# Setup stage of a fused two-block window-attention kernel: how its tables, vectors and input are loaded, and where the next stage's buffers are made

**Profile.** One profiled execution on the slowest core, in us unless ns is written; L12 is line 12 of the kernel. 1 busy time (PEld: TensorE's weight loads), 2 busy tenths in 40 slices (PEclk: granted clock), 3 DMA queues, 4 the chain that ended last, 5 costly groups with the idle time before them and its releaser, 6 DMA issues. The chain is left out here.

```text
span 4828.8 us, 121617 instructions
## 1 busy us (share of the span) xinstructions
PE 4531.3 (94%) x46974; PEld 3154.3 (65%) x46974; DVE 4075.5 (84%) x6656; ACT 3786.0 (78%) x6727; POOL 1294.6 (27%) x968
## 2 busy tenths in 40 slices
PE   2899999996999999999999999999999999999934
PEld 1577777774666666666666666666666666666623
DVE  5688888884988899899989889998898898898923
ACT  0577777774888888888888888888888888888844
POOL 0455555552222122122212222221222122122100
PEclk7899999997999999999999999999999999999976
DMA  7566666662222222222222222222222222222168
GB/s 235 138 162 160 163 162 161 162 155 72 68 70 69 64 70 72 70 68 69 71 66 69 72 70 65 71 70 69 71 69 69 66 69 73 69 67 71 52 288 362
DMA packets 501725, 499.98 MB, mean 104 GB/s; under 512 B 283612, under 2 KB 402472, under 8 KB 498472
## 3 DMA queue, kind: packets, MB, share of 16 engines
q1 hardware_dynamic: 483752, 438.19, 34.0%
q10 hardware_dynamic: 16400, 28.38, 1.6%
q0 software_dynamic: 1008, 25.69, 1.3%
HBM read 208.21 MB, written 78.27 MB: 59 GB/s over the span
## 5 line engine op out<-in xcount | busy, mean ns | idle before, releaser
L1203 DVE CUSTOM_DVE_ANT_0 g_probs<-g_s_ps,gbias 128x1024 f32<-128x1024 f32 x1568 | 1903.4, 1214 | 28.8 <-PE g_s_ps L1058 26.4
L1141 ACT ACTIVATE g_probs<-g_probs,row_min 128x1024 f32<-128x1024 f32 x1568 | 1796.6, 1146 | 18.9 <-DVE row_min L1203 17.9
L1038 PEld LDWEIGHTS g_t_ps<-ident,g_probs 128*128 128x128 f32 x12544 | 1401.9, 141 | 419.6 <-issue 289.3
L1038 PE MATMUL g_t_ps<-ident,g_probs 128*128 128x128 f32 x12544 | 1672.4, 276 | 0.4 <-ACT g_probs L1141 0.2
L1192 DVE COPY g_probs_t<-g_t_ps 128x512 f32<-128x512 f32 x1568 | 1076.8, 687 | 336.8 <-PE g_t_ps L1038 333.9
L1132 ACT ACTIVATE g_probs_t<-g_t_ps 128x512 f32<-128x512 f32 x1568 | 933.5, 595 | 461.0 <-PE g_t_ps L1038 458.2
L1058 PE MATMUL g_s_ps<-g_kstack,g_qstack 128*128 128x512 f16 x3136 | 934.3, 380 | 15.2 <-DMA g_qstack<-g_ql 14.6
L1081 PE MATMUL g_o_ps<-g_probs_t,g_vals 128*32 128x256 f32 x12544 | 838.8, 385 | 0.4 <-DVE g_probs_t L1192 0.4
L1081 PEld LDWEIGHTS g_o_ps<-g_probs_t,g_vals 128*32 128x32 f32 x12544 | 327.9, 109 | 466.0 <-issue 268.4
L1254 POOL TENSOR_SCALAR fin<-g_y,out_b_g 128x512 f32<-128x512 f32 x98 | 153.5, 1566 | 807.9 <-issue 791.0
L1058 PEld LDWEIGHTS g_s_ps<-g_kstack,g_qstack 128*128 128x128 f16 x3136 | 306.9, 98 | 34.7 <-DMA g_qstack<-g_ql 14.9
(11 more groups left out here) (149 smaller groups left out, 5557.5 us busy)
## 6 DMA issues: line engine op xcount, KB each, us to landing
stack<-parts SPq DMA_DIRECT2D x1024, 98.0 KB, 2.3
chunk<-in_x SPq DMA_DIRECT2D x49, 512.0 KB, 8.2
strip<-in_x SPq DMA_DIRECT2D x32, 784.0 KB, 7.4
net<-done_strip SPq DMA_DIRECT2D x32, 784.0 KB, 4.4
tokens<-net SPq DMA_DIRECT2D x196, 128.0 KB, 2.8
g_kstack<-g_kh SPq DMA_DIRECT2D x392, 64.0 KB, 2.0
g_kstack<-g_kl SPq DMA_DIRECT2D x392, 64.0 KB, 2.0
g_qstack<-g_qh SPq DMA_DIRECT2D x392, 64.0 KB, 2.0
```

The costliest lines, as they stand in the source:

```text
L1038: mm = t.transpose(t_ps[:, k, m * P:(m + 1) * P], probs[:, u % BUFS, at:at + P], c["ident"][:, :])
L1141: a.activation(of, of, ACT.Exp, bias=row_min[:, u % BUFS:u % BUFS + 1], scale=-1.0, accum_out=row_sum[:, v % 2, u:u + 1]).then_inc(exp_don ...
L1203: v_.tensor_tensor_reduce(probs[:, s % BUFS, :], s_ps[:, b, :], c["gbias"][:, h, at:at + GW, :].rearrange("p r c -> p (r c)"), 1.0, 3.0e38 ...
```

**Timings so far.**

| what | value |
|---|---|
| kernel before, median of 3 runs | 4829.82 us |
| profiled execution, its own time | 4830.43 us |
| profiled execution, span | 4828.8 us |
| mean granted TensorE clock | 0.97 of full speed |
| PE / DVE / ACT / POOL busy, share of the span | 94% / 84% / 78% / 27% |
| DMA moved | 499.98 MB, mean 104 GB/s |

**Reference program.**

```python
# x: (1, 128, 224, 224) float32
x = x + L0(_gn(x))                    # _gn: group norm, 32 groups of 4 channels, over the whole image
# L0: two transformer blocks
net = window_partition(x, 7, 7)       # 1024 windows of 49 tokens, 128 channels
net = tblock(net, b_...)              # "b": block windows
net = window_partition(net, 32, 32)   # 49 windows of 1024 tokens
net = tblock(net, g_...)              # "g": grid windows
def tblock(x, ...):
    net = mha(x, ...) + x             # 4 heads of 32, softmax(q k * sqrt(32) + bias[rel_idx])
    net = layernorm(net, ln_g, ln_b)
    return (net @ fc1_w.T + fc1_b) @ fc2_w.T + fc2_b + net
```

**Modification.** Both bias tables are loaded with one long contiguous run for each partition (3938 elements for "g", 4 x 163 for "b") in place of many runs of 32 or 7 elements, and the wanted rows are picked out by the access pattern of the matmul; they are loaded first on ScalarE's queue, and the "g" table of the four heads now lies on 128 partitions. TensorE turns the "g" table before it folds the weights, through four PSUM banks in place of two. The ten short vectors are loaded by GpSimd's queue. The input loads are unrolled; the weight folding on VectorE lies at chunks 34, 37 and 41 in place of chunk 21. The block stage's `strip`, `xn`, `stack`, `vals` and `probs` are made ahead of setup; setup's GpSimd clears them and setup's SyncE loads the first strip into them.

```diff
+BRUN = (BREL - 1) * BREL + BW
...
+GRUN = GREL * (GREL - 1) + GW
...
-        with ExitStack() as own:
-            setup_stage(nc, own, x_flat, w, kept)
-        with ExitStack() as own:
-            block_stage(nc, own, x_flat, net_flat, kept)
+        with ExitStack() as early:
+            first = block_buffers(nc, early)
+            with ExitStack() as own:
+                setup_stage(nc, own, x_flat, w, kept, first)
+            with ExitStack() as own:
+                block_stage(nc, own, x_flat, net_flat, kept, first)
...
+def block_buffers(nc, early):
...
+    wide = STRIP + PAD - BT
+    return dict(strip=sb("strip", [P, STRIP]), xn=sb("xn", [P, 2, wide]),
+                stack=[sb(f"stack{h}", [P, 2, NH, STRIP // 2 + PAD - BT], F16) for h in range(2)],
+                vals=sb("vals", [P, 2, UPS, WPU * 2 * 2 * HD]), probs=sb("probs", [P, 2, PPU, NH, PAD]),
+                x_in=early.enter_context(nc.semaphore("b_x_in")), zeroed=early.enter_context(nc.semaphore("b_zeroed")))
+
+
+def setup_stage(nc, own, x_flat, w, c, first):
...
-    gbias_in = sb("gbias_in", [GW, NH, GREL, GW])
-    bbias_in = sb("bbias_in", [P, NH, BT])
-    flip_g, flip_b = sb("flip_g", [GW, GW]), sb("flip_b", [P, P])
+    gbias_in = sb("gbias_in", [P, GRUN])
+    bbias_in = sb("bbias_in", [BW, NH, BRUN])
+    flip_g, flip_b = sb("flip_g", [P, GW]), sb("flip_b", [BW, BW, 2, PAD])
...
     pe = sem("setup_pe")
     act = sem("setup_act")
-    n_loads = 0
-    groups = NCHUNK // CHUNKS_IN
-
     with nc.Block() as block:
         @block.sync
         def _(sp):
-            def load_chunk(i, b):
-
-                sp.dma_start(chunk[:, b, :], x_flat[:, bass.ds((i * CHUNKS_IN + b) * CHUNK, CHUNK)]
-                             ).then_inc(chunk_in[b], 16)
-
-            for b in range(CHUNKS_IN):
-                load_chunk(0, b)
-            with sp.Fori(1, groups) as i:
-                for b in range(CHUNKS_IN):
-                    sp.wait_ge(chunk_used, (i - 1) * CHUNKS_IN + b + 1)
-                    load_chunk(i, b)
+            for i in range(NCHUNK):
+                b = i % CHUNKS_IN
+                if i >= CHUNKS_IN:
+                    sp.wait_ge(chunk_used, i - CHUNKS_IN + 1)
+                sp.dma_start(chunk[:, b, :], x_flat[:, i * CHUNK:(i + 1) * CHUNK]).then_inc(chunk_in[b], 16)
+            sp.dma_start(first["strip"][:, :], x_flat[:, 0:STRIP]).then_inc(first["x_in"], 16)
         @block.scalar
         def _(eng):
             nc.scalar.preload_act_table_set("natural_log_exp_and_others")
+
+            table = w["g_table"]
+            for h in range(NH):
+                src = bass.AP(table.tensor, h * GREL * GREL, [[1, GW], [1, GRUN]])
+                eng.dma_start(gbias_in[GW * h:GW * (h + 1), :], src).then_inc(gbias_loaded, 16)
+
+            src = bass.AP(w["b_table"].tensor, 0, [[1, BW], [BREL * BREL, NH], [1, BRUN]])
+            eng.dma_start(bbias_in[:, :, :], src).then_inc(bbias_loaded, 16)
             n = 0
             for p in "bg":
...
                     (c["proj_t"][p][:, :], w[p + "_proj_t"]),
                     (fc1[p][:, :, :], w[p + "_fc1_w"].rearrange("(t p) c -> p t c", p=P)),
                     (fc2_t[p][:, :, :], w[p + "_fc2_t"].rearrange("(t p) c -> p t c", p=P)),
-                    (c["proj_b"][p][:, :], w[p + "_proj_b"]),
-                    (vecs[p][:, 0:1], w[p + "_ln_g"]),
-                    (vecs[p][:, 1:2], w[p + "_ln_b"]),
-                    (vecs[p][:, 2:3], w[p + "_fc2_b"]),
-                    (vecs[p][:, 3:3 + ET], w[p + "_fc1_b"]),
                 ):
                     eng.dma_start(dst, src).then_inc(loaded, 16)
                     n += 1
             assert n == N_LOADS
-            table = w["g_table"]
-            for h in range(NH):
-                src = bass.AP(table.tensor, h * GREL * GREL, [[1, GW], [GREL, GREL], [1, GW]])
-                eng.dma_start(gbias_in[:, h, :, :], src).then_inc(bias_loaded, 16)
-
-            eng.wait_ge(bias_zero, 1)
-            table = w["b_table"]
-            for par in range(2):
-                for i in range(BW):
-                    for h in range(NH):
-                        src = bass.AP(table.tensor, h * BREL * BREL + (BW - 1 - i) * BREL,
-                                      [[1, BW], [BREL, BW], [1, BW]])
-                        dst = bbias_in[PAD * par + BW * i:PAD * par + BW * (i + 1), h, :]
-                        eng.dma_start(dst.rearrange("p (a b) -> p a b", a=BW), src).then_inc(bias_loaded, 16)
-
             for n in range(BIAS_PIECES):
-                h, e = n // (GSPAN // PIECE_ROWS), n % (GSPAN // PIECE_ROWS) * PIECE_ROWS
+                h, e = n % NH, n // NH * PIECE_ROWS
                 eng.wait_ge(reordered, n + 1)
-                eng.activation(gbias[:, h, e:e + PIECE_ROWS, :], ps[:, n % 2, 0:PIECE_ROWS * GW],
+                eng.activation(gbias[:, h, e:e + PIECE_ROWS, :], ps[:, BIAS_BANKS[h], 0:PIECE_ROWS * GW],
                                ACT.Copy, scale=-1.0).then_inc(bias_kept, 1)
             eng.wait_ge(reordered, BIAS_PIECES + 1)
-            eng.activation(bbias[:, :, :].rearrange("p h m -> p (h m)"), ps[:, BIAS_PIECES % 2, 0:NH * BT],
+            eng.activation(bbias[:, :, :].rearrange("p h m -> p (h m)"), ps[:, BIAS_BANKS[0], 0:NH * BT],
                            ACT.Copy).then_inc(bias_kept, 1)
             eng.wait_ge(dve, D_GROUPVAR)
...
         @block.gpsimd
         def _(pool):
-            pool.memset(bbias_in[:, :, :], 0.0).then_inc(bias_zero, 1)
             pool.memset(ident[:, :], 0.0).then_inc(made, 1)
             pool.memset(group_avg[:, :], 0.25).then_inc(made, 1)
             pool.memset(mean_w[:, :], 1.0 / P).then_inc(made, 1)
             pool.memset(eps[:, :], EPS).then_inc(made, 1)
             pool.memset(flip_g[:, :], 0.0).then_inc(made, 1)
-            pool.memset(flip_b[:, :], 0.0).then_inc(made, 1)
+            pool.memset(flip_b[:, :, :, :], 0.0).then_inc(made, 1)
             pool.wait_ge(made, 6)
             pool.affine_select(out=ident[:, :], in_=ident[:, :], compare_op=ALU.not_equal, fill=1.0,
                                base=0, pattern=[[-1, P]], channel_multiplier=1).then_inc(made, 1)
...
             pool.affine_select(out=g3, in_=g3, compare_op=ALU.is_ge, fill=0.0, base=3,
                                pattern=[[4, P // 4], [0, 4]], channel_multiplier=-1).then_inc(made, 1)
-            pool.affine_select(out=flip_g[:, :], in_=flip_g[:, :], compare_op=ALU.not_equal, fill=1.0,
-                               base=-(GW - 1), pattern=[[1, GW]], channel_multiplier=1).then_inc(made, 1)
-            for first in FLIPS_B:
-                v = flip_b[:, first:first + BW]
-                pool.affine_select(out=v, in_=v, compare_op=ALU.not_equal, fill=1.0, base=-(first + BW - 1),
-                                   pattern=[[1, BW]], channel_multiplier=1).then_inc(made, 1)
+            for h in range(NH):
+                if h:
+                    pool.wait_ge(made, 9 + h)
+                pool.affine_select(out=flip_g[:, :], in_=flip_g[:, :], compare_op=ALU.not_equal, fill=1.0,
+                                   base=-(GW * h + GW - 1), pattern=[[1, GW]], channel_multiplier=1).then_inc(made, 1)
+            pool.affine_select(out=flip_b[:, :, :, :], in_=flip_b[:, :, :, :], compare_op=ALU.not_equal, fill=1.0,
+                               base=-(BW - 1), pattern=[[-BW, BW], [0, 2], [1, PAD]], channel_multiplier=1
+                               ).then_inc(made, 1)
+
+            n = 0
+            for p in "bg":
+                for dst, src in (
+                    (c["proj_b"][p][:, :], w[p + "_proj_b"]),
+                    (vecs[p][:, 0:1], w[p + "_ln_g"]),
+                    (vecs[p][:, 1:2], w[p + "_ln_b"]),
+                    (vecs[p][:, 2:3], w[p + "_fc2_b"]),
+                    (vecs[p][:, 3:3 + ET], w[p + "_fc1_b"]),
+                ):
+                    pool.dma_start(dst, src).then_inc(vecs_loaded, 16)
+                    n += 1
+            assert n == N_VECS
+            zeroed = first["zeroed"]
+            pool.memset(first["probs"][:, :, :, :, :], 0.0).then_inc(zeroed, 1)
+            pool.memset(first["vals"][:, 0, :, :], 0.0).then_inc(zeroed, 1)
+            pool.memset(first["vals"][:, 1, :, :], 0.0).then_inc(zeroed, 1)
+            pool.memset(first["xn"][:, :, STRIP:], 0.0).then_inc(zeroed, 1)
+            for half in range(2):
+                pool.memset(first["stack"][half][:, 0, :, STRIP // 2:], 0.0).then_inc(zeroed, 1)
         @block.tensor
         def _(t):
+            t.wait_ge(made, 9 + NH + 1)
+            t.wait_ge(gbias_loaded, 16 * NH)
+            for n in range(BIAS_PIECES):
+                h, e = n % NH, n // NH * PIECE_ROWS
+                if n >= NH:
+                    t.wait_ge(bias_kept, n - NH + 1)
+                rows = gbias_in[GW * h:GW * (h + 1), :]
+                for a in range(RPT):
+
+                    at = e + RPT - 1 - a
```

(97 more changed lines are left out.)

**Estimate beforehand.** DMA was taken to bound setup at about 78 us; statistics end at 80, and with 2.8, 3.4 and 1 us more normalization starts near 87.5, 42 us earlier, all kept at the end: 4788 us, range 4781 to 4802.

**Effect.** The kernel now needs 0.62% less time.

| | before | after |
|---|---|---|
| median | 4830.35 us (4829.61 to 4832.43, 4 runs) | 4800.35 us (4798.74 to 4804.24, 4 runs) |
| ratio to before | | 0.9938, 95% interval 0.9921 to 0.9956 |
| profiled execution, span | 4828.8 us | 4797.0 us |
| first strip's normalization starts | 129.51 us | 96.32 us |
| statistics end | 90.62 us | 89.70 us |

The kernel became 30.0 us faster (0.6%). The forecast said 42 us; its range, 4781 to 4802, just holds the time.

What follows compares the result with a forecast made beforehand.

Steps and rivals of the forecast that it cites:

- this wait: After the statistics are aggregated at 93.43 us: VectorE waits 24.15 us for TensorE's table turning, which would move under the input load.
- The clearing: Start of the block stage: the first normalization waits 9.48 us for GpSimd's clearing, which would be done in setup.
- The stop for the short vectors: Ahead of the folding in setup: VectorE stops 9.52 us for the last short vector; later folding would find its data.
- The step that failed: Setup: 29.2 MB at 390 GB/s take 75 us, about 78 with start and short packets; VectorE ends near 80.
- The forecast's own way to the other side: Setup's loads: vector writes and overlapping "g" runs slow DMA or stall folding; losing 42 us and 15 more gives 4845 us.
- the larger of two totals: Setup: DMA at about 78 us bounds it, over VectorE's 61.6 us of statistics plus about 8.5 us of folding.
- Folding had been put at 8.5 us: VectorE's weight folding in setup: about 8.5 us, besides 61.6 us for statistics.
- From the front to the end: Whole kernel: nothing overlaps across stages there, so all 42 us gained before the first normalization should come off the end.
- its terms 2.8, 3.4 and 1: From statistics to first normalization: aggregation 2.8 us, two group matmuls and small chain about 3.4, change of stage about 1.

**Why the prediction was right in its direction and too large in its size.**

**The main cause of the gain: the "b" table's load.** Before, the "b" table came by 56 small loads, issued from 48 to 81 us; the last landed at 90.4 us, and TensorE turned neither table before that. Its 25.8 us of turning then lay behind the statistics (90.62 us), and VectorE waited 24.15 us for it. With one load in place of these 56 in the kernel before, and the seven small matmuls that go with it, turning began at 54.8 us, the wait fell to 0.75 us, the first normalization moved from 129.5 to 107.0 us, and the kernel took 4811.0 us beside 4835.0: 24.0 us less, where the whole change gave 30.0. The forecast named this wait, and that the turning began only with the last "b" run.

The first normalization of the changed kernel comes 33.2 us earlier. VectorE's waits ahead of it account for 31.8 us of that: 23.4 us less for TensorE behind the statistics, 9.5 less for the vectors, 8.9 less for the clearing, 3.2 less for TensorE's answers in the folding, and 13.2 more for chunks.

**Not the order on TensorE.** Turning the "g" table ahead of the folding is part of the change, and looked like the cure for the same wait. With the turning put back behind the folding in the changed kernel, the first normalization came at 97.2 us in place of 96.3, and the time was 4797.3 us, no longer than the changed kernel's 4800.4. That is so with the quicker turning of the changed kernel (77.1 to 87.9 us); the old 25.8 us in that place would have ended at about 103 us, an estimate, behind the statistics.

**The clearing: right.** The wait of 9.48 us of the first normalization for GpSimd's clearing is 0.61 in the changed kernel. With the clearing and the first strip's load put back into the block stage it returns at 9.48 us, the normalization starts at 105.6 us, and the kernel takes 4811.7 us, 22.1 us less than the kernel before measured beside it in place of 30.0.

**The stop for the short vectors: gone, but not cashed.** VectorE's 9.52 us in front of the folding are no longer in the trace, as forecast. That GpSimd's queue did it, and not the later place of the folding, was not tried by itself, nor was the unrolled input load. The gain of this step is more than offset by the next.

**The step that failed: setup taken as bound by DMA at a flat 390 GB/s, with VectorE some 2 us behind it, ending the statistics at 80 us.** They ended at 89.70 us. Two terms were too small.

The first is the "g" table, 2 MB in four loads at the very start. It was priced at 390 GB/s like everything else, 5.2 us, and cost 8.9 us: the changed kernel without this load had the statistics done at 80.84 us and the normalization at 87.47 us. In the changed kernel the rate was 188 GB/s in the first 8 us and 234 in the next 12, where before it was 266 and 390. VectorE's first chunk came at 8.23 us in place of 5.39, and it then stood another 6.82 and 1.95 us. Some of that is the load's form. Each of the four loads writes 32 partitions. When one load over 128 partitions filled the buffer with as many bytes (the heads' own tables left out), its packets took 608 ns each in place of 1086, it landed at 10.5 us in place of 17.8, and the normalization came at 93.0 us in place of 96.3, 3.3 us of the 8.9. What was read made no difference: filled from separate rows of the input in place of the overlapping table, the buffer was full at 17.5 us. The other 5.6 us are close to the 5.2 us that 2.02 MB take at 390 GB/s, ahead of the chunks. The forecast's own way to the other side, that the overlapping "g" runs slow the shared DMA engines, came true in the slowing, though not by the overlap.

The Trainium skill, "SBUF — State Buffer", section "Door 1: The DMA port swizzle", says that a load's rate depends on how many of SBUF's 16 ports its partitions reach, and that partitions 0 to 31 reach 8 of them. The traces agree: 183 to 188 GB/s in the first 8 us with loads of 32 partitions, whatever the source, and 278 with one of 128. They had four loads in the one case and one in the other, and no run changed the partitions alone.

The second term has nothing to do with the table. The forecast less its 5.2 us would have the chunks in at 72.8 us and the statistics done at 74.8; without the load the last packet of a chunk ended at 75.7 us and the statistics at 80.84. So of the 9.7 us by which the statistics came later than forecast, 3.7 are the table's and 6.0 are not: 2.9 of these lie in the chunks' arrival and 3.1 in VectorE's distance behind it, 5.1 us and not 2.

**Why nothing caught up.** The forecast took the larger of two totals, 78 us of DMA over 70.1 us of VectorE. But VectorE's waits and its folding lie one behind the other and add up: 23.1 us idle for chunks + 61.7 us of statistics + 4.9 us of folding (the rest) = 89.7 us. Without the "g" load it is 14.2 + 61.7 + 4.9 = 80.8 us. From 48.70 us on VectorE never waits for a chunk in the changed kernel, so it is the bound there, though the DMA engines look full, and the folding, which lies at 66 to 80 us, is added whole. Folding in the first 48 us, where VectorE waits in any case, was not tried. Folding had been put at 8.5 us, 3.6 too much, as the old stretch had TensorE's answers in it.

**From the front to the end.** The first normalization is 33.2 us earlier, the span of the profiled execution 31.8, the median 30.0. That all of it arrives is as forecast. The one to three microseconds between are within what the unchanged block stage varies by from one execution to the next, so no cause is given for them. With 9.7 us lost at the statistics and 0.9 won behind them (expected 7.5 us from there to the normalization, where its terms 2.8, 3.4 and 1 add up to 7.2; measured 6.6) the forecast of 42 us becomes 33.2.

**What to carry to other kernels.**

Follow a wait to the last thing that lands: one counter for the loads of both tables let 56 loads of 1.3 KB hold up 25.8 us of matmuls, and with that mended and the matmuls quicker, their order was worth 0.9 us. Price each load by what it shares the DMA engines with and by its form, not by the rate of the stage: 2 MB to 32 partitions at a time, ahead of the stream that feeds the bound engine, cost 8.9 us. Do not take the larger of two engines' totals where one waits for the other in one part and is the bound in the next: add up the line of the engine that ends last. Time that this engine lost at the first chunks stayed lost here; to load the large table later, behind the first chunks, is what that suggests, and was not tried.

**What the hardware showed that was not expected.**

**A shown clock of 1.00 that is no measurement.** The 128 records of the "g" turning took 25.82 us in the kernel before, where the granted clock was 0.50 (90 to 124 us), and 25.82 us in the kernel with the "b" load changed, where the windows show 1.00. That looks like the same time at both levels of TensorE's clock, and is not shown to be. The trace of that second execution has no record of the clock before 112.4 us, and the windows print 1.00 where there is none. What shows the pace is the same group of eight matmuls in three traces, first the kernel before (clock records from 49.4 us on, 1.00), then the changed one (0.50), then the one with the "b" load changed (no record):

```profile
50.10 1.03 PE L317 MATMUL ps_setup<-vecs_b,fc_t_b 128*128 128x1 f32 x8
```

```profile
72.28 1.84 PE L351 MATMUL ps_setup<-vecs_b,fc_t_b 128*128 128x1 f32 x8
```

```profile
50.00 1.84 PE L308 MATMUL ps_setup<-vecs_b,fc_t_b 128*128 128x1 f32 x8
```

The third goes at the pace of 0.50, less than 5 us ahead of the turning. So both turnings were most likely at the lower level, and what the higher one would make of them is open.

**Four heads at once.** With the four heads on four groups of 32 partitions and in four PSUM banks, the same 64 matmuls (128 records, each still shown at 1002 ns) took 10.2 us busy in place of 25.8. The Trainium skill, "TensorEngine Tiling (Array Packing)", section "Key Properties", says that tiles of the array work independently and can multiply in parallel; that agrees with 10.2 against 25.8 us, but rows and banks were changed together here, and no run tells them apart.
